# A list scheduler that charges TensorE for entering the weighing products, and a new order

**Profile.** The page is one execution under the profiler, slowest core; times in us unless marked ns, Lnnn a source line. Parts: engine busy times, 40 slices in busy tenths (PEclk is TensorE's granted clock), DMA queues, the critical chain, the costliest instruction groups (busy, mean ns, idle before and its releaser), DMA issues.

```text
span 548.8 us, 10543 instructions; the slowest of 8 cores (541.9 to 548.8 us)
## 1 busy us (share of the span) xinstructions
PE 512.6 (93%) x3896; PEld 336.7 (61%) x3896; DVE 372.3 (68%) x1111; ACT 319.6 (58%) x675; POOL 125.6 (23%) x186
## 2 busy tenths in 40 slices
PE   6789999979899999999999999998999799999995
PEld 6657776866545675488666565675666465544442
DVE  6967457696999942564899998877897856342121
ACT  5597436786985846163387876374478786522110
POOL 2121223643331322061053322223212000000000
PEclk9999999997999999999999999999999899999999
DMA  6854932231405004023660131043342220000001
GB/s 165 230 144 140 293 47 77 68 93 46 118 2 144 34 0 137 2 57 90 197 177 24 32 95 53 2 119 88 107 161 56 61 89 3 3 0 0 0 1 38
DMA packets 48613, 43.81 MB, mean 80 GB/s; under 512 B 14482, under 2 KB 39954, under 8 KB 48434
## 3 DMA queue, kind: packets, MB, share of 16 engines
q1 hardware_dynamic: 48562, 43.14, 28.2%
HBM read 31.47 MB, written 1.70 MB: 60 GB/s over the span
## 4 chain that ended last, share of the span: by engine, by line
PE 60%; ACT 12%; DVE 9%; SPq 7%; DMA 5%; issue 5%; POOL 2%; POOLq 0%; DVEq 0%; ACTq 0%
PE ps L1997 9%; PE ps L1866 8%; PE ps L1840 7%; PE ps L1938 5%; SPq L1569 5%; PE ps L1879 4%; PE ps L1907 4%; DMA big<-in_fp_scales 3%; PE ps L1679 3%; PE ps L1948 3%; ACT area L2217 3%; PE ps L1978 3%; PE ps L2015 2%; SPq L1446 2%; PE ps L1811 2%
## 5 line engine op out<-in xcount | busy, mean ns | idle before, releaser
L2723 DVE TENSOR_REDUCE peaks<-ps 128x4 f32<-128x512 f32 (+2 forms) x208 | 135.0, 677 | 14.3 <-PE ps L1801 8.4
L2217 ACT ACTIVATE area<-ps 128x512 f32<-128x512 f32 x208 | 112.2, 608 | 35.3 <-PE ps L1840 33.9
L1840 PE MATMUL ps<-qt,kt 128*128 128x128 bf16 (+1 forms) x576 | 73.1, 248 | 6.6 <-DMA qt<-sh 5.6
L1840 PEld LDWEIGHTS ps<-qt,kt 128*128 128x128 bf16 x576 | 44.4, 100 | 36.0 <-issue 11.7
L2484 POOL TENSOR_SCALAR_AFFINE_SELECT area<-area 128x512 f32<-128x512 f32 x64 | 41.5, 660 | 103.5 <-ACT area L2217 103.3
L1866 PE MATMUL ps<-area,vs 128*32 128x128 f32 (+1 forms) x1152 | 62.6, 329 | 1.2 <-POOL area L2484 0.5
L2197 ACT ACTIVATE ps<-cbf 128x512 f32<-128x512 bf16 x64 | 38.2, 604 | 16.0 <-DVE peaks L2723 13.7
L1907 PE MATMUL ps<-xt,wp 128*128 128x256 f32 x176 | 46.3, 401 | 0.8 <-ACT xt L2239 0.5
L2022 PE MATMUL ps<-ident 128*128 128x128 f32 x274 | 40.1, 288 | 5.1 <-DMA ident<-in_ident 5.1
L1866 PEld LDWEIGHTS ps<-area,vs 128*32 128x32 f32 x1152 | 28.0, 109 | 24.1 <-issue 7.8
L2022 PEld LDWEIGHTS ps<-ident 128*128 128x128 f32 x274 | 36.5, 202 | 5.5 <-DMA ident<-in_ident 5.1
(11 more groups left out here) (268 smaller groups left out, 945.3 us busy)
## 6 DMA issues: line engine op xcount, KB each, us to landing
big<-in_ffn_gu SPq DMA_DIRECT2D x10, 512.0 KB, 10.4
qt<-qp SPq DMA_DIRECT2D x78, 64.0 KB, 2.3
wp<-in_attn_w SPq DMA_DIRECT2D x3, 1536.0 KB, 8.1
big<-in_ffn_w SPq DMA_DIRECT2D x1, 3072.0 KB, 11.0
wd<-in_attn_w SPq DMA_DIRECT2D x3, 1024.0 KB, 6.2
kt<-qp SPq DMA_DIRECT2D x36, 64.0 KB, 2.3
qt<-qp SPq DMA_DIRECT2D x48, 32.0 KB, 2.0
area<-in_ffn_down SPq DMA_DIRECT2D x1, 1536.0 KB, 10.0
```

The costliest lines, as they stand in the source:

```text
L1840: mm = pe.matmul(bank[:, at:at + width(n) - lo], kt[:, attn_of(n) % 2, g % 8, key * P:(key + 1) * P], qt[:, p % QSLOTS, GQ * (g % 2) + h_, ...
L2217: act.activation(probs[:, at * 512:(at + 1) * 512], bank_of("exp", g, i), ACT.Exp, scale=1.0 / 16 if attn_of(g // 8) == 1 else 0.25).then_ ...
L2723: dve.tensor_reduce(to, blocks, AX.X, ALU.max, negate=True).then_inc(made["negmax"], 1)
```

**Old kernel.**

| | before |
|---|---|
| median of 3 runs | 548.66 us (548.38 to 549.44) |
| profiled execution, its own time | 550.62 us |
| its span on the slowest core (core 4) | 548.8 us |
| spans of the 8 cores | 541.9 to 548.8 us |
| granted clock of the cores, mean | 0.982 to 0.994 |
| busy: TensorE, VectorE, ScalarE, GpSimd | 93%, 68%, 58%, 23% |
| chain that ended last: TensorE, ScalarE, VectorE | 60%, 12%, 9% |

**Computes.**

```python
scores = jnp.einsum('bqhd,bkhd->bhqk', q, k) * SM_SCALE
scores = jnp.where(mask[None, None], scores, jnp.finfo(scores.dtype).min)
probs = jax.nn.softmax(scores, axis=-1)
ctx = jnp.einsum('bhqk,bkhd->bqhd', probs, v).reshape(B, S, HIDDEN)
out = jnp.einsum('bsh,oh->bso', ctx, w_dense) + b_dense
```

**Modification.**

`try_out` keeps a flag, `weighing`, which says whether the last piece given to TensorE was a `pv`. A `pv` that follows something else takes 206 ns more in the model; the durations of `pv` themselves are 113 or 114 ns shorter than they were (112 for those of the late steps). While the flag is set, a `pv` that can begin is ranked 3000 ns higher. Some other durations of the model are changed (the inverse, spread and turned factors on VectorE, the hi and mid parts on ScalarE, the set-out of `put`), and the whole table `SHIFTS` has new values. No instruction is added or taken away, apart from filler matmuls (`busy`), which the model inserts where TensorE would idle.

```diff
     if kind == "pv":
         n = k[0] // 8
-        ns = (574, 574) if late(n) and lane(n) else (357, 357) if late(n) else (1003, 789) if lane(n) else (571, 358)
+        ns = (462, 462) if late(n) and lane(n) else (244, 244) if late(n) else (889, 676) if lane(n) else (457, 244)
         return [("PE", "pv", k, ns[k[1]])]
...
-        return [("ACT", "ot", k, act_ns(w) + 110), ("DVE", "mix", k, 992 if w > P else 602), ("DVE", "inverse", k, 470 if w > P else 300),
-                ("DVE", "spread", k, 80 + w // 3), ("DVE", "turned", k, 64 + w), ("DVE", "ctn", k, dve_ns(w))]
+        return [("ACT", "ot", k, act_ns(w) + 110), ("DVE", "mix", k, 992 if w > P else 602), ("DVE", "inverse", k, 179 if w > P else 150),
+                ("DVE", "spread", k, 70 + w // 2), ("DVE", "turned", k, 96 + w), ("DVE", "ctn", k, dve_ns(w))]
...
-                ("DVE", "rope", k, dve_ns(w)), ("ACT", "hi", k, act_ns(w) + 90), ("DVE", "rest", k, dve_ns(w)),
-                ("ACT", "mid", k, act_ns(w) + 90), ("POOL", "lo", k, pool_ns(w) - 55)] + (
+                ("DVE", "rope", k, dve_ns(w)), ("ACT", "hi", k, act_ns(w) + 46), ("DVE", "rest", k, dve_ns(w)),
+                ("ACT", "mid", k, act_ns(w) + 46), ("POOL", "lo", k, pool_ns(w) - 55)] + (
...
-SETOUT, LANDING = {"put": 1100, "cw": -600, "load_ffn1": -300, "load_gu": -300, "load_experts": -700}, 900
+SETOUT, LANDING = {"put": 900, "cw": -600, "load_ffn1": -300, "load_gu": -300, "load_experts": -700}, 900
...
+SWITCH, STAY = 206, 3000
...
-        clock, moved, port = Clock(), 0, 0
+        clock, moved, port, weighing = Clock(), 0, 0, False
...
-                    found.append((begin, -rank[engine, name, key], name, key, ns, bank, part, at))
+                    stays = STAY if name == "pv" and weighing and engine == "PE" else 0
+                    found.append((begin, -rank[engine, name, key] - stays, name, key, ns, bank, part, at))
...
             if engine == "PE":
+                ns += SWITCH if name == "pv" and not weighing else 0
+                weighing = name == "pv"
                 while free["PE"] + BUSY_NS / clock.rate(int(free["PE"] / clock.BIN + 1e-9)) + clock.margin(free["PE"]) <= begin:
```

More of the change, by code:

```diff
@@ L842, in margin @@
         return min(max((self.activity(int(begin / self.BIN + 1e-9)) - 1500) / 3, MARGINS[0]), MARGINS[1])
[L845 to L859, removed]
[9 rows of a table removed]
[L869 to L891, removed]
-          ('probs', 5): 23444, ('proj', 0): 6798, ('proj', 1): -5481, ('proj', 2): 753, ('proj', 3): 1275, ('proj', 4): -17244,
-          ('proj', 5): 24198, ('put', 0): -7700, ('put', 1): 1792, ('put', 2): 101, ('put', 3): 3412, ('put', 4): -774,
-          ('put', 5): 1740, ('pv', 0): 1665, ('pv', 1): -411, ('pv', 3): -2861, ('pv', 4): 3672, ('pv', 5): -13045,
-          ('qm', 0): 2162, ('qm', 1): -2182, ('queries', 1): -2252, ('qx', 0): 6655, ('qx', 1): 443, ('resid', 0): 1577,
-          ('resid', 1): -2088, ('resid', 2): 3249, ('resid', 3): 1855, ('rest', 0): 4137, ('rest', 1): -56681,
-          ('rest', 2): 1276, ('rest', 3): -5433, ('rest', 4): -759, ('rest', 5): -9792, ('rms', 0): 27232, ('rms', 1): -14010,
-          ('rope', 0): 5871, ('rope', 2): -3930, ('rope', 3): -7912, ('rope', 4): 2463, ('rotations', 1): 37745,
-          ('rotations', 2): -1341, ('rotations', 3): 4872, ('routed', 2): -11146, ('routed', 3): -381, ('rstd', 0): 11614,
-          ('rstd', 1): 270, ('rstd', 2): -13716, ('rstd', 3): -5540, ('rstd', 4): -129, ('rstd', 5): -8809, ('scan', 0): -11,
-          ('scan', 1): 20674, ('scan', 2): -2093, ('scan', 3): -8677, ('scan', 4): 24368, ('scan', 5): -1307,
-          ('scan', 6): 9899, ('scan', 7): -44, ('second_part', 0): 9473, ('second_part', 1): 7804, ('second_part', 2): 9072,
-          ('second_part', 3): 12, ('second_part', 4): -10757, ('sel', None): -7413, ('sh', 0): -4532, ('sh', 1): 195,
-          ('sh', 2): -693, ('sh', 4): -1079, ('sh', 5): 8951, ('shift', 0): 1208, ('shift', 2): -343, ('shift', 3): 5541,
-          ('shift', 4): 12303, ('shift', 5): -5048, ('shift_in', 0): 470, ('shift_in', 1): -12967, ('shift_in', 2): -133,
-          ('shift_in', 3): -6158, ('shift_in', 4): 1423, ('shift_in', 5): -399, ('sine', 0): -8901, ('sine', 1): -1303,
-          ('sine', 2): -4716, ('sine', 3): 14246, ('sine', 4): -12348, ('sine', 5): 2799, ('split', 1): -5152,
-          ('split', 2): 2793, ('split', 4): 2916, ('split', 5): 12924, ('spread', 0): 711, ('spread', 1): -12926,
-          ('spread', 2): 196, ('spread', 3): -1011, ('spread', 4): -7219, ('sq', 0): -7010, ('sq', 1): -14459,
-          ('squares', 0): -4680, ('squares', 1): -9137, ('squares', 2): 7697, ('squares', 3): 3109, ('squares', 4): -1976,
-          ('squares', 5): -20184, ('stats', 0): -24555, ('stats', 1): -4381, ('stats', 2): -8178, ('stats', 3): -2343,
-          ('stats', 4): 1022, ('stats', 5): -6357, ('store', 1): 6507, ('summed', 0): 7010, ('summed', 1): -197,
-          ('summed', 2): 900, ('summed', 3): 681, ('summed', 4): -16919, ('summed', 5): 3415, ('sums', 1): -623,
-          ('sums', 2): -3392, ('sums', 3): -326, ('sums', 4): -11196, ('sums', 5): -1066, ('swap', 0): -9532,
-          ('swap', 1): 5513, ('swap', 2): -1764, ('swap', 3): -2392, ('swap', 4): -8825, ('swap', 5): 17809,
-          ('tab_a', None): -1020, ('tab_b', None): 3747, ('tab_c', None): -1289, ('tab_d', 1): 2715, ('tab_d', 2): 863,
-          ('tab_d', 3): -10860, ('tab_d', 4): -4405, ('tab_d', 5): 14115, ('tab_d', 6): -18753, ('tab_d', 7): -112,
-          ('tab_d', 8): -1678, ('tab_d', 9): 2709, ('tab_pow', None): 5188, ('tabs', 1): 990, ('tabs', 2): 3027,
-          ('tabs', 3): -4775, ('th', 0): 976, ('th', 1): -1367, ('th', 2): -1604, ('th', 3): 3902, ('th', 4): -823,
-          ('th', 5): -2015, ('th', 6): -12317, ('th', 7): -972, ('th', 8): -6742, ('th', 9): 3827, ('turn', 0): -9032,
-          ('turn', 1): -1639, ('turn', 2): -14177, ('turn', 3): 6748, ('turn', 4): -716, ('turn', 5): 15003,
-          ('turn', 6): -3568, ('turn', 7): -978, ('turn3', 0): -13886, ('turn3', 1): -1852, ('turned', 0): 9920,
-          ('turned', 1): -11832, ('turned', 2): 77719, ('turned', 3): 26024, ('turned', 4): -8967, ('turned', 5): 10,
-          ('up', 0): -1331, ('up', 1): -18, ('ut', 0): -5423, ('ut', 1): -8229, ('ut', 2): 6216, ('ut', 3): -1319,
-          ('ut', 4): -6560, ('ut', 6): -17769, ('ut', 8): -2268, ('ut', 9): -421, ('vadded', 0): 1508, ('vadded', 1): -79031,
-          ('vfilled', 2): -50, ('vfilled', 4): 256, ('vfilled', 5): -3157, ('vproj', 0): 8164, ('vproj', 2): -3221,
[4 rows of a table removed]
@@ new lines @@
+SWITCH, STAY = 206, 3000
+SHIFTS = {('ag', 3): 1642, ('agc', 2): -9844, ('agc', 3): -3120, ('base', 2): -67983, ('base', 3): -92486,
+          ('begin', None): -1468, ('centre_out', 0): -47012, ('centre_out', 1): -3539, ('clear_rows', None): 3418,
+          ('codesum', 0): 2415, ('codesum', 1): 1120, ('codesum', 2): 702, ('codesum', 3): 4069, ('cosine', 0): 552,
+          ('cosine', 1): -34082, ('cosine', 2): -14961, ('cosine', 3): -231, ('cosine', 4): 1205, ('cosine', 5): -17216,
+          ('ctn', 0): 4107, ('ctn', 1): 192, ('ctn', 2): 1233, ('ctn', 3): 2897, ('ctn', 4): -7883, ('cut', 0): -3317,
+          ('cut', 1): -121, ('cut', 2): -1280, ('cut', 3): 6299, ('cw', 1): -2127, ('decode', 0): 2227, ('decode', 1): -6428,
+          ('decode', 2): 412, ('decode', 3): 3905, ('dense', 0): -420, ('dense', 1): 24, ('dense', 2): 3632,
+          ('dense', 3): -821, ('dense', 4): -21866, ('dense', 5): -15129, ('down', 0): -9128, ('down', 1): 5956,
+          ('down3', 0): -15238, ('down3', 1): -3955, ('e_done', 2): 904, ('e_done', 3): -11112, ('exp', 0): -51,
+          ('exp', 1): 20244, ('exp', 2): -449, ('exp', 3): -432, ('exp', 4): -1731, ('exp', 5): 97, ('f', 0): 16280,
+          ('f', 1): -5501, ('f', 2): -9095, ('f', 3): -7562, ('f', 4): -6121, ('f', 5): -8001, ('f', 6): -13035, ('f', 7): 928,
+          ('first_part', 0): 175, ('first_part', 1): -1692, ('first_part', 2): -619, ('first_part', 4): -2384,
+          ('first_part', 5): 8010, ('frstd', 0): 13248, ('frstd', 1): -3482, ('fstat', 0): 1611, ('fstat', 1): 15539,
+          ('ft', 0): 9763, ('ft', 1): -15035, ('ft', 2): 1335, ('ft', 3): -1921, ('ft', 4): 12338, ('ft', 5): -1667,
+          ('ft', 6): 4304, ('ft', 7): -2188, ('fxn', 0): -4472, ('fxn', 1): 382, ('gate', 0): -6298, ('gate', 1): -8446,
[12 rows of a table added]
+          ('inh', 1): -692, ('inverse', 0): -7842, ('inverse', 1): 7240, ('inverse', 2): -3207, ('inverse', 3): -262,
+          ('inverse', 4): -1979, ('inverse', 5): -11137, ('last', 0): 5161, ('last', 1): -1873, ('least', 1): -4739,
+          ('least', 3): 7782, ('least', 4): 9479, ('least', 5): 17873, ('left', 0): 13939, ('left', 1): -1364,
+          ('left', 2): -3338, ('left', 3): 170, ('left', 4): 11326, ('left', 5): -701, ('lo', 0): -2417, ('lo', 1): -5171,
```

(50 more changed lines are left out.)

**Forecast.** The prediction took TensorE to bound the kernel: 20 to 35 fewer entries at 0.2 us save 4 to 7 us, about two thirds arrive, so 548.7 - 3.5 = 545.2 us, between 541.0 and 549.4.

**Effect.** New time over old: 0.9886, so faster.

The kernel after takes 542.71 us (median) against 548.93 for the kernel before in the same set of runs: 6.2 us less, a ratio of 0.9886 with a 95% interval of 0.9868 to 0.9904. Some runs are slowed on one half of the chip; they count in the medians but not in the ratios, so where the two disagree the ratios hold. Of the profiled execution (542.85 us) the slowest core has a span of 541.1 us.

A forecast was written before the change was run, and what follows sets the result against it.

The forecast's parts named there:

- TensorE sets the pace: Whole kernel: TensorE, busy in 93% of the span, bounds it; time is won only by its instructions, idle time or clock.
- An entry costs 0.2 us: TensorE's weighing: a half that joins the one before it saves some 0.1 to 0.24 us, taken as 0.2.
- Some 80 runs, 20 to 35 entries fewer: TensorE's order: the 96 weighing halves stand in some 80 runs; joining removes 20 to 35 entries, 4 to 7 us.
- finished probabilities in stock: Lone weighing halves starting 1.98 us apart with scores between them looked like finished probabilities waiting to be weighed.
- Two thirds of 4 to 7 us arrive: Whole kernel: about two thirds of TensorE's saving reaches the kernel's time, taken as 3.5 us.
- the reshuffle: Transfers, ranks and buffer hand-overs all change order: plus or minus 2 us on the kernel's time.
- The way to the slower side: Longer weighing holds scores back; ScalarE runs dry, TensorE waits or clocks lower: 551 us; chance of slower 0.18.

**Why the prediction was right, and which term was too small.**

The kernel takes 542.7 us; forecast were 545.2 us, with 541.0 to 549.4 as the range, and faster as the likelier side. The main cause of the 6.2 us is that TensorE goes over to the weighing products 32 times less. The weighing is done in 96 halves; before, they stood in 80 runs, after, in 48. With 48 small extra matmuls, one between every two halves that stand together, and the order of all work left alone, the kernel after took 549.7 us (ratio to before 1.0005); with the same matmuls behind the runs it took 542.3 us (0.9877). By the ratios that is 7.0 us for 48 entries. In proportion it makes 4.7 us for 32, about 3.3 to 6.1 by the intervals; lone halves have the same spacings in the old order (1.00 and 0.79 us), but that as much of the price would reach the kernel's time there is taken over, not shown. The other 1.5 us would belong to the rest of the new order and of the corrected durations, and the intervals leave room for that rest to be nothing. It wasn't isolated.

Step by step:

- **TensorE sets the pace.** Right, with a limit: of 9.8 us that 48 entries cost TensorE, 7.0 came through to the kernel's time, and idle time took up the rest.
- **An entry costs 0.2 us.** Right. It was read from three places of the old trace (lone halves of 1.00 and 0.79 us, three in a run in 2.51, scores ahead of a half 0.08 us longer), which give 0.12 to 0.22 us and not quite the 0.24 that was named as the upper end; the extra matmuls gave 0.20 us in the sum and 0.22 in one place. The program's own new figure is 206 ns. The Trainium skill, in "TensorEngine Tiling (Array Packing)", section Key Properties, says "Changing tiling mode (not just tile) drains the TensorE". Score units and the extra matmuls use 128 columns of the array, the weighing 4 tiles of 32 columns (128\*128 or 96\*128, and 128\*32 in the rows). The trace agrees that such a change costs: the next half waits 0.16 us behind a single small matmul, and the same matmuls among themselves cost 0.06. It is the change of tiles and not that from bf16 to float32: eight float32 products on 128 columns take 0.99 us ahead of the weighing, which is float32 too, and 0.89 ahead of bf16 scores.
- **Some 80 runs, 20 to 35 entries fewer.** Right: 80 runs, 32 fewer. The reading behind it, that halves spaced 2 us apart mean finished probabilities in stock, held only in part. In the new order 29 of the 48 runs hold two halves or more and the weighing hardly waits (0.8 us in the mean of the cores). But with 22 halves moved up in the old order, the weighing waited 3.7 us, against 1.0 before.
- **Two thirds of 4 to 7 us arrive, and the reshuffle gives nothing on average: 3.5 us.** This is the mis-sized term. 32 entries at 0.20 us are 6.5 us, near the top of the 4 to 7, and about 0.7 of it came through (7.0 of 9.8). That is 4.7 us where 3.5 were taken; the remaining 1.5 us, if they are real, are the reshuffle, for which the range had allowed 2 us either way. That it fell on the good side was luck as far as the prediction goes, since it gave no reason for a direction.
- **The way to the slower side: scores held back, one more stretch at the lower clock.** It didn't come in the kernel after: in the mean of the cores ScalarE's idle time ahead of the probabilities fell from 33.3 to 26.4 us, and the granted clock rose from 0.97 to 1.00 in the stretch of 400 to 450 us, while in that of 100 to 150 us it fell from 0.97 to 0.95. TensorE's idle time rose by 2.8 us. But the danger was real. With up to three pieces moved ahead of each run and no entry added, the kernel took 570.8 us (ratio to before 1.0351), by the ratios 26 us more than the kernel after. With 22 halves moved up by hand in the old order, and 18 entries fewer, it took 553.1 us, 3 us more than before by the ratio (1.0056). The joins paid in the order that was planned with them and not in the one that wasn't.

**What to carry to other kernels.**

Where a tensor engine alternates between products on the full array and products on 32-column tiles, look at the start-to-start spacing of a lone group against a joined one, and of the piece ahead of the group against the same piece elsewhere. The two differences, about 0.1 us each here, are the price of a change, and the number of changes times that price bounds what grouping can win; the mean duration of one matmul hides it (329 and 332 ns). Put the price into the planner and let it plan the whole again: joining by hand in a finished plan removed 18 changes and lost 3 us, in part because some of the groups moved up then waited for their inputs (3.7 us ahead of the weighing instead of 1.0). To price a change of order, put a small neutral instruction where the change would be, with a control that has it elsewhere, rather than move work.

**What was not expected of the hardware.**

48 extra matmuls of 128 columns in bf16 cost no measurable time behind the runs (542.3 us against 542.7 in the kernel after; 3.6 us of TensorE in the sum), and 7.0 us more between the halves. The position in the order decided the price of the same instruction: 3.6 / 48 = 0.07 us of TensorE in one place, (58.9 + 7.7 - 53.2) / 48 = 0.28 in the other.
